# Attention scores: plain fp32 products over eight rows from stacks filled inside SBUF, in place of bfloat16 parts sent through DRAM, with the batch loop unrolled

## The diff under test

q and k stay fp32. Their rows are ordered by group of four heads, and four DMAs copy the 32 rows of each group inside SBUF to 8 rows of `stack`, at partitions 32g to 32g+7. There are two stacks, used by turns. The score products are then fp32 over 8 rows, in row tile g and column tile h. The groups go in the order 0, 2, 1, 3, and the third and fourth wait for the last product of the first and second. The steps `part0` and `split` go on ScalarE and GpSimd. The loop over the batches is a Python loop, so that every turn has its own instructions.

```diff
-PRE_STEPS = ("qk", "part0", "split", "v", "xb")
+PRE_STEPS = ("qk", "v", "xb")
...
-            with eng.Fori(1, B - 2) as i:
+            for i in range(1, B - 2):
                 work(i - 1, i, i + 1, i + 2)
...
-            def store_parts(b):
-                if not is_first(b):
-                    sp.wait_ge(stack_in, STACK * b)
-                    apart(sp)
-                sp.wait_ge(part2_done, b + 1)
-                apart(sp)
-                for dram, n in ((q_dram, PARTS), (k_dram[0:PARTS], PARTS), (k_dram[PARTS:], PARTS - 1)):
-                    sp.dma_start(dram.rearrange("n p t -> p n t"), parts[:, 0:n, 0 if dram is q_dram else 1, :])\
-                        .then_inc(parts_out, 16)
-
-            def stack(b):
-
-                sp.wait_ge(parts_out, PARTS_OUT * b + PARTS_OUT)
-                apart(sp)
-                if not is_first(b):
-                    sp.wait_ge(sc_mm, 4 * b)
-                    apart(sp)
-                one = PARTS * HD
-                q_rows, k_rows = (dram.rearrange("n (d h) t -> (n d) (h t)", h=H) for dram in (q_dram, k_dram))
-                for n in range(PARTS):
-
-                    for dst, src in ((q_stack, q_rows[0:one, :]), (k_stack, k_rows[n * HD:n * HD + one, :])):
-                        sp.dma_start(dst[n * one:(n + 1) * one, :, :].rearrange("p h t -> p (h t)"), src)\
-                            .then_inc(stack_in, 16)
+            def stack_qk(b):
+
+                sp.wait_ge(q_out, b + 1)
+                apart(sp)
+                sp.wait_ge(k_out, b + 1)
+                apart(sp)
+                if b > 1:
+                    sp.wait_ge(sc_mm, 4 * (b - 1))
+                    apart(sp)
+                for g in range(G):
+                    sp.dma_start(stack[b % 2][32 * g:32 * g + HD, :, :, :], qk[32 * g:32 * (g + 1), :, :])\
+                        .then_inc(stack_in, 16)
...
-                    elif step[0] == "part0":
-                        pool.wait_ge(part0_done, bp + 1)
-                        pool.tensor_tensor(rest[:, :, :], qk[:, :, :], parts[:, 0], ALU.subtract).then_inc(rest_done, 1)
-                    elif step[0] == "split":
-                        pool.wait_ge(part1_done, bp + 1)
-                        pool.tensor_tensor(parts[:, 2], rest[:, :, :], parts[:, 1], ALU.subtract).then_inc(part2_done, 1)
...
-                        for g in range(G):
+
+
+                        st = stack[ba % 2]
+                        for place, g in enumerate((0, 2, 1, 3)):
+                            if place > 1:
+                                pe.wait_ge(group_mm, 2 * (4 * ba + t) + place - 1)
+                            r = slice(32 * g, 32 * g + HD)
                             for s in range(SBT):
                                 n = SBT * t + s
-
                                 k0 = W if n == 0 else 0
                                 for h in range(HG):
                                     last = pe.matmul(sc[W * h:W * (h + 1), g, s, k0:2 * W],
-                                                     q_stack[:, HG * g + h, W * n:W * (n + 1)],
-                                                     k_stack[:, HG * g + h, W * (n - 1) + k0:W * (n + 1)],
-                                                     start=True, stop=True, tile_position=(0, W * h))
+                                                     st[r, h, 0, W * n:W * (n + 1)],
+                                                     st[r, h, 1, W * (n - 1) + k0:W * (n + 1)],
+                                                     start=True, stop=True, tile_position=(32 * g, W * h))
+                            if place < 2:
+                                last.then_inc(group_mm, 1)
                         last.then_inc(sc_mm, 1)
```

More of the change, by code:

```diff
@@ L25 @@
 MASKED = -1e30
-PARTS = 3
-ROWS = PARTS * PARTS * HD
 LATE = 5
@@ L44 @@
     ACT=[("scores", 0), ("logits",), ("logits_t",), ("silu", 0), ("exp", 0), ("scores", 1), ("qk",),
-        ("silu", 1), ("part0",), ("exp", 1), ("silu", 2), ("gates_t",), ("scores", 2), ("silu", 3), ("keep",),
-        ("split",), ("exp", 2), ("silu", 4), ("scores", 3), ("silu", 5), ("exp", 3), ("silu", 6), ("silu", 7),
+        ("silu", 1), ("exp", 1), ("silu", 2), ("gates_t",), ("scores", 2), ("silu", 3), ("keep",),
+        ("exp", 2), ("silu", 4), ("scores", 3), ("silu", 5), ("exp", 3), ("silu", 6), ("silu", 7),
         ("heads_t",), ("silu", 8), ("store",), ("v", 0), ("v", 1), ("v", 2), ("x1_t",), ("v", 3)],
@@ L52 @@
         ("pv", 3), ("norm",), ("silu", 7), ("proj",), ("up", 7), ("x1",), ("silu", 8), ("up", 8), ("x1_t",)],
-    POOL=[("scores", 0), ("exp", 0), ("scores", 1), ("part0",), ("exp", 1), ("scores", 2), ("split",),
-        ("exp", 2), ("gate", 1), ("scores", 3), ("gate", 2), ("exp", 3), ("gate", 3), ("norm",), ("gate", 4),
+    POOL=[("scores", 0), ("exp", 0), ("scores", 1), ("exp", 1), ("scores", 2), ("exp", 2), ("gate", 1), ("scores", 3), ("gate", 2), ("exp", 3), ("gate", 3), ("norm",), ("gate", 4),
         ("proj",), ("xb",), ("gate", 5), ("gate", 6), ("gate", 7), ("gate", 8)],
@@ L59 @@
         ("pv", 3), ("heads_t",), ("proj",), ("v",), ("x1_t",)],
-    ACT=[("scores", 0), ("exp", 0), ("scores", 1), ("qk",), ("exp", 1), ("part0",), ("scores", 2), ("split",),
-        ("exp", 2), ("scores", 3), ("exp", 3), ("heads_t",), ("v", 0), ("v", 1), ("v", 2), ("x1_t",), ("v", 3)],
+    ACT=[("scores", 0), ("exp", 0), ("scores", 1), ("qk",), ("exp", 1), ("scores", 2), ("exp", 2), ("scores", 3), ("exp", 3), ("heads_t",), ("v", 0), ("v", 1), ("v", 2), ("x1_t",), ("v", 3)],
     DVE=[("scores", 0), ("exp", 0), ("scores", 1), ("pv", 0), ("exp", 1), ("scores", 2), ("exp", 2),
         ("scores", 3), ("pv", 1), ("exp", 3), ("pv", 2), ("pv", 3), ("proj",), ("x1",), ("x1_t",)],
-    POOL=[("scores", 0), ("exp", 0), ("scores", 1), ("exp", 1), ("part0",), ("scores", 2), ("split",),
-        ("exp", 2), ("scores", 3), ("exp", 3), ("proj",), ("xb",)],
+    POOL=[("scores", 0), ("exp", 0), ("scores", 1), ("exp", 1), ("scores", 2), ("exp", 2), ("scores", 3), ("exp", 3), ("proj",), ("xb",)],
 )
@@ L96, in build @@
     gates_dram = nc.dram_tensor("gates_scratch", [E, N], F32, kind="Internal").ap()
-    q_dram = nc.dram_tensor("q_parts", [PARTS, HD * H, N], BF16, kind="Internal").ap()
-    k_dram = nc.dram_tensor("k_parts", [2 * PARTS - 1, HD * H, N], BF16, kind="Internal").ap()
     ctx = ExitStack()
@@ L136, in build @@
         qk = sb("qk", [128, 2, N])
[L137 to L140, removed]
+        stack = [sb("stack%d" % n, [128, HG, 2, N]) for n in range(2)]
         vbd = sb("vbd", [128, SB, G, HG, HD + 1])
@@ L196, in build @@
         q_mm, q_out = sem("q_mm"), sem("q_out")
-        rest_done = sem("rest_done")
-        part0_done, part1_done, part2_done = sem("part0_done"), sem("part1_done"), sem("part2_done")
-        parts_out = sem("parts_out")
         stack_in = sem("stack_in")
@@ L202, in build @@
         v_mm, v_out = sem("v_mm"), sem("v_out")
-        sc_mm = sem("sc_mm")
+        sc_mm, group_mm = sem("sc_mm"), sem("group_mm")
         own_out = sem("own_out")
@@ L241, in build @@
         CONST_IN = 16 * 13
-        PARTS_OUT = 16 * 3
-        STACK = 16 * 2 * PARTS
+        STACK = 16 * G
         block = ctx.enter_context(nc.Block())
@@ L271, in batch_of @@
             def batch_of(dram, b):
-                return dram[b, :, :] if isinstance(b, int) else dram[bass.ds(b, 1), :, :].rearrange("b r c -> (b r) c")
+                return dram[b, :, :]
             def load_xt(b):
@@ L353, in _ @@
-            store_parts(0)
+            def stack_qk(b):
[5 more added lines that the diff above has]
+                    sp.wait_ge(sc_mm, 4 * (b - 1))
+                    apart(sp)
+                for g in range(G):
+                    sp.dma_start(stack[b % 2][32 * g:32 * g + HD, :, :, :], qk[32 * g:32 * (g + 1), :, :])\
+                        .then_inc(stack_in, 16)
@@ L354, in _ @@
             load_xt(1)
-            stack(0)
+            stack_qk(0)
             load_x(1)
-            store_parts(1)
             load_xt(2)
-            stack(1)
+            stack_qk(1)
             load_x(2)
[L361 to L377, removed]
-                spread_gates(b)
-                store(b - 1)
+            for b in range(B):
+                spread_gates(b)
+                if b + 3 < B:
+                    load_xt(b + 3)
+                if b + 2 < B:
+                    stack_qk(b + 2)
+                if b > 0:
+                    store(b - 1)
+                if b + 3 < B:
+                    load_x(b + 3)
@@ L404, in work @@
                             pool.wait_ge(const_in, CONST_IN)
+                            pool.wait_ge(const_pool, 7)
                         else:
@@ L487, in work @@
                         if not first_pre:
-                            act.wait_ge(rest_done, bp)
+                            act.wait_ge(stack_in, STACK * bp)
```

(2 more changed lines are left out.)

## What the kernel has to compute

```python
# x: (8, 512, 128) fp32; 16 heads of 8 values; window of 32 keys, causal
qkv = x @ qkv_w.T + qkv_b
q, k, v = ...                                   # (B, 16, 512, 8) each
attn = einsum('bhnd,bhmd->bhnm', q, k) * 8 ** -0.5
attn = attn + slopes[:, None, None] * rel       # rel = key - query
attn = where(abs(rel) >= 32, -inf, attn)
attn = where(rel > 0, -inf, attn)
out = einsum('bhnm,bhmd->bhnd', softmax(attn), v)
x = layernorm(x + out @ proj_w.T + proj_b)
# router: top 2 of 16 experts by sigmoid(x @ gate_w + gate_b), weights normalised
# every expert: silu(x @ wg[e]) * (x @ wu[e]) @ wd[e], 128 -> 64 -> 128
x = layernorm(x + shared_mlp(x) + weighted_sum_of_the_two_experts(x))
```

## Where the time went without the edit

| what | before |
|---|---|
| median time | 481.76 us |
| span of the profiled execution | 479.9 us |
| TensorE matmul (PE) busy | 343.9 us (72%), 5352 instructions |
| TensorE weight load (PEld) busy | 268.7 us (56%) |
| VectorE (DVE) busy | 316.9 us (66%) |
| GpSimd (POOL) busy | 233.7 us (49%) |
| ScalarE (ACT) busy | 179.0 us (37%) |
| DMA moved | 55.34 MB |

### Its profile

How to read it: one execution, slowest core, us unless ns; L and a number is a source line. 1 busy time by engine, 2 the same in 40 slices (tenths; PEclk the granted TensorE clock), 3 DMA queues, 4 the chain that set the end, 5 groups by cost and what they waited for, 6 DMA issues and landing times.

```text
span 479.9 us, 13505 instructions
## 1 busy us (share of the span) xinstructions
PE 343.9 (72%) x5352; PEld 268.7 (56%) x5352; DVE 316.9 (66%) x700; ACT 179.0 (37%) x380; POOL 233.7 (49%) x187
## 2 busy tenths in 40 slices
PE   4113563998399777998499949985798767985883
PEld 1003452577267664777377737774576646773572
DVE  0203533985679684987589767978498759776672
ACT  3603224442436153444344353525262533331231
POOL 3303821465627661576436652757158623463082
PEclk9565585899789995999699978998699959997998
DMA  6681175077702982097606870398109720800350
GB/s 194 207 168 34 62 184 111 1 159 204 168 5 59 243 177 75 3 211 198 138 0 142 228 180 0 83 238 172 56 10 255 157 63 5 177 5 20 76 120 27
DMA packets 32029, 55.34 MB, mean 115 GB/s; under 512 B 2880, under 2 KB 20096, under 8 KB 30848
## 3 DMA queue, kind: packets, MB, share of 16 engines
q1 hardware_dynamic: 32000, 54.93, 47.5%
HBM read 44.17 MB, written 10.75 MB: 114 GB/s over the span
## 4 chain that ended last, share of the span: by engine, by line
DMA 39%; DVE 19%; PE 15%; issue 10%; POOL 9%; SPq 5%; ACT 3%; DVEq 0%; POOLq 0%; ACTq 0%
DMA k_stack<-k_parts 25%; DMA k_parts<-parts 14%; PE pd L740 5%; POOL parts L429 4%; SPq L350 3%; DVE ga L617 3%; DVE pt L649 2%; POOL sf L414 2%; DVE sf L639 2%; SPq L335 2%; PE sc L796 2%; POOL p_prev L421 1%; DVE mx L643 1%; DVE y L688 1%; PE m L708 1%
## 5 line engine op out<-in xcount | busy, mean ns | idle before, releaser
L434 POOL TENSOR_TENSOR hid<-hid,gate_rows 128x512 f32<-128x512 f32 x64 | 80.7, 1274 | 48.6 <-DMA gate_rows<-gates_scratch 34.9
L468 ACT ACTIVATE th<-pg 128x512 f32<-128x512 f32 (+1 forms) x72 | 42.9, 596 | 129.2 <-PE pg L710 129.2
L815 PE MATMUL bank<-vbd,p_own 128*32 128x36 f32 x1024 | 62.0, 206 | 26.6 <-POOL p_prev L421 18.1
L414 POOL TENSOR_TENSOR sf<-sf,mx 128x512 f32<-128x512 f32 x32 | 33.5, 1047 | 95.2 <-DVE mx L643 95.2
L815 PEld LDWEIGHTS bank<-vbd,p_own 128*32 128x32 f32 x1024 | 58.2, 116 | 35.5 <-issue 35.4
L421 POOL TENSOR_TENSOR p_prev<-pt,alibi_prev 128x512 f32<-128x512 f32 x32 | 56.2, 1756 | 41.4 <-DVE pt L649 41.4
L740 PEld LDWEIGHTS pd<-wd,hid 128*128 128x128 f32 x512 | 69.2, 207 | 8.9 <-issue 4.3
L740 PE MATMUL pd<-wd,hid 128*128 128x128 f32 x512 | 71.0, 291 | 1.2 <-POOL hid L434 1.2
L819 PE MATMUL bank<-vbd,p_prev 128*32 128x36 f32 x960 | 60.4, 203 | 0.0
L624 DVE SCALAR_TENSOR_TENSOR hid<-ga,pu 128x512 f32<-128x512 f32 (+1 forms) x72 | 49.1, 682 | 15.1 <-PE pu L710 14.1
L819 PEld LDWEIGHTS bank<-vbd,p_prev 128*32 128x32 f32 x960 | 57.1, 117 | 0.0
(11 more groups left out here) (97 smaller groups left out, 643.3 us busy)
## 6 DMA issues: line engine op xcount, KB each, us to landing
gate_rows<-gates_scratch SPq DMA_DIRECT2D x32, 512.0 KB, 8.1
q_stack<-q_parts SPq DMA_DIRECT2D x24, 384.0 KB
k_stack<-k_parts SPq DMA_DIRECT2D x24, 384.0 KB
q_parts<-parts SPq DMA_DIRECT2D x8, 384.0 KB, 8.7
k_parts<-parts SPq DMA_DIRECT2D x8, 384.0 KB, 9.1
xtin<-in_xt SPq DMA_DIRECT2D x8, 256.0 KB, 9.2
xtv<-in_xt SPq DMA_DIRECT2D x8, 256.0 KB, 9.0
xin<-in_x SPq DMA_DIRECT2D x8, 256.0 KB, 9.5
```

The source lines that it names most:

```text
L414: pool.tensor_tensor(flat, flat, mx[:, t % 2, :].rearrange("p (a w) -> p a w", w=1) .broadcast_to([128, G * SBT, W]), ALU.subtract).then_i ...
L434: pool.tensor_tensor(hid[:, j, :], hid[:, j, :], gate_rows[:, j - 1, :], ALU.mult).then_inc(gated, 1)
L468: act.activation(th[0:rows, j % 2, :], pg[0:rows, :], ACT.Tanh, scale=0.5).then_inc(tanh_out, 1)
L815: last = pe.matmul(dst, p_own[:, t % 2, g, s, :], vbd[:, b_, g].rearrange("p h d -> p (h d)"), start=True, stop=(b_ == 0), tile_position=( ...
```

## Measured

Change in run time: +6.5%.

The changed kernel takes 512.98 us (median of 4 runs, 511.87 to 515.54); the kernel before took 481.44 us in the same session (4 runs, 480.88 to 483.01). The ratio is 1.0647, with a 95% interval of 1.0611 to 1.0683: 6.5% slower. In what follows a median is of all runs of a kernel, while a ratio leaves out runs over 1.5% above its fastest.

A forecast was written before the change was run, and what follows sets the result against it. It took TensorE, in order and nearly full, as the bound, beside a loop through memory for the stacks. It summed 482 - 37 - 8 + 22 to some 460 to 464 us and predicted 464, range 448 to 506.

The forecast's parts named there:

- the gain of 45: TensorE's waits over the span: 37 us less for the stacks and 8 us less for GpSimd.
- the price of 22: Score products in fp32: 30 us for longer steps, less 8 us hidden in TensorE's other idle time.
- Removing the wait for the stacks: TensorE's 37.3 us wait for stacks: without the DRAM round trip and with a second stack, nearly all goes, minus 37.
- GpSimd's relief: Ahead of the value products: two subtractions of about 2.15 us leave GpSimd, giving back 5 to 10 us.
- The length of a score step: Score step of 64 products: from 0.94 to about 1.9 us in fp32, 30 us over 32 steps.
- at the same pace per instruction: Score steps: each fp32 product becomes two instructions, each still taking about 15 ns.
- unrolling I count as nothing: Loop over the batches: making it a Python loop was given no cost.
- Hiding part of the price: Longer fp32 score steps: say 8 us of the 30 us hidden in TensorE's other idle time.
- The rival, that it ends slower: Score products: fp32 pairs hold back the next tile, step some 3.5 us, about 500 us in all; slower given 0.38.

## Looking back

### Why the prediction was wrong

The prediction was 464 us, in a range of 448 to 506; the kernel took 513.0 us, 6.5% more than before, on the other side and outside the range.

**The main cause.** Each fp32 score product is two instructions, and TensorE does not get its instructions as fast as it now uses them up in dense stretches. With the scores in bfloat16 and everything else as changed, the kernel took 452.8 us; with each of those bfloat16 products merely issued twice, it took 500.0 us; in fp32 it took 513.0 us. So 47 of the 60 us between come with the doubled number of instructions, and 13 with fp32 in place of bfloat16. Of the 47, some 15 us are the second issues themselves (0.48 us more in each of 32 steps at full clock, an estimate). The rest is the work of gaps in which TensorE waited for the next block of 16 KB of instructions and of products that ran at the low clock. Between the traces of these two kernels (spans of 445.3 and 498.0 us) the busy time of the scores rose by 20.6 us, that of the other products by 22.0, the gaps by 27.8 (7.5 to 35.3), and all other waits fell by 16.8, which adds up to the 53 us between the spans within 1 us. How much of the clock's part the gaps themselves cause was not separated.

The forecast was a sum: 482 us, less 37 for the stacks and 8 for GpSimd, plus 22 for fp32 (30 for longer steps less 8 hidden), which makes 459 us, though it was given as 460 to 464. By the run with bfloat16 scores the gain of 45 was 29 (482.0 to 452.8), and the price of 22 was 60 (452.8 to 513.0).

**Removing the wait for the stacks: the wait went, the gain was put too high.** TensorE's wait for them was to go almost whole, minus 37 us. It went from 37.3 to 2.8 us. GpSimd's relief was put at 5 to 10 us; TensorE's wait for it fell by 11.6 us (18.1 to 6.5) in the fp32 kernel. But put to the test without fp32, with score products as long as before (26.9 us of busy time against 26.6), this half of the change gained 29 us (482.0 to 452.8) and not 45. There TensorE did not wait for stacks at all; its wait for GpSimd fell by 5.4 us (to 12.7), but a wait of 7.7 us for ScalarE (its tile `vbd`) had come and the gaps had grown from 4.1 to 7.5 us.

**The length of a score step: near the mark by luck.** It was put at 1.9 us, with a pace of 15 ns for each instruction kept. The pace was read from steps of 0.94 us, which ran at the low clock (granted clock 0.50); in the same turn a step at full clock took 0.69 us, 10.8 ns for each product. In fp32 a step takes 1.73 us at full clock (13.5 ns for each instruction) and 2.50 us at the low one, which is 2.5 and 2.7 times as long and not twice. So "at the same pace per instruction" does not hold, and 1.9 us is neither of the two. Over 32 steps the busy time rose by 39.2 us (26.6 to 65.8), where the sum had 30. The Trainium skill (TensorEngine Tiling (Array Packing), section Tiling Modes) says that tiles run their loads and products in parallel; the trace agrees, since fp32 value products, eight in a row in one column tile, take about 60 ns each for 36 columns, and score products of 64 columns 27 ns each across the tiles.

**What failed: pricing only the time of an instruction and not its delivery.** A step of scores was to double "at the same pace per instruction", with "unrolling I count as nothing". A score step in fp32 is 128 products and 128 weight loads, a whole block of 16 KB, used up in 1.73 us, and blocks start no faster than one in 3.2 us, mostly 3.6 or more. Where such a step and a step of value products stand close together, TensorE runs dry: 33.3 us of gaps in place of 4.1. Products the change did not touch took 20.3 us more than before. They are as fast as before at either clock, but 98 us of their time in place of 58 fell into stretches at 1.2 GHz. Some of these follow a gap (after one of 2.4 us the granted clock was 0.60 in the next 4.1 us); others were there before and were then spent waiting.

**Unrolling: small, and no cure in its absence.** On the kernel before it costs 3.4 us (485.6 against 482.2). On the fp32 kernel, putting the loops back (with one stack, and nops that carry its waits) made 522.8 us: the loop's instructions were then fetched anew in each turn (65 blocks against 21), with gaps of 2.7 to 3.4 us at the jump back. The unrolled kernel with the same stack and nops took 505.1 us (495.0 to 506.1). In bfloat16 the same loop needed no fetches in mid-run and took 449.7 us.

**Hiding part of the price: not refuted.** 8 us of longer steps were to vanish in TensorE's other idle time. All of its waits together fell from 127.7 to 99.5 us, with the new gaps of 33.3 us inside. Without gaps and stacks they fell from 86.3 to 63.4 us, of which GpSimd's relief is 11.6, so 11 us of other idle time were filled. Whether longer steps or the gaps filled them the trace does not tell; the wait for VectorE ahead of the last transposes did not shrink (28.3 to 27.8). The price that these 8 us were taken off was what was wrong.

**The rival, that it ends slower: right in direction, with another mechanism.** It had the two instructions of a product hold back the next tile, a step of 3.5 us and 500 us in all. The steps show no such blocking: 1.73 us at full clock, 27 ns for each product where it had 55. That its 500 us lie near the 513 measured is luck.

What stays open: why the unrolled kernel with one stack and nops is 7 to 18 us faster than the changed one. Its instructions stand otherwise against the edges of blocks, but that was not tried.

### What to carry to other kernels

Count instructions as well as their time: when a change multiplies small products on TensorE (fp32 takes two instructions for each), look at how many microseconds one block of 16 KB, here about 126 loads and as many products, lasts in the densest stretch, not on average (8.7 us here, and still 33.3 us of gaps); below about 4 us the engine can run dry. Gaps put down to "issue" at distances that are multiples of one number of instructions, with blocks of the instruction queue landing just before they end, are the sign. A gap can cost more than its length, since the products behind it may run at the low clock. Read the clock of a row before its pace is carried over: here the same step took 0.69 or 0.94 us. If such a kernel must stay, the same data movement with fewer, cheaper products (here bfloat16, if its precision is enough) gets the gain that the copy inside SBUF has to give.

### What the runs showed of the hardware

- Instruction delivery can bound TensorE: in all the runs, blocks of 16 KB started 3.0 us apart at the least, and in the changed kernel TensorE went on 1.2 to 1.8 us after a block had landed (19 of 20 gaps over 0.5 us).
- A loop whose body is small keeps its instructions (0 or 1 blocks in 90 us in bfloat16); with some 1850 loads and products a turn in place of 1338, every turn fetched them again (nine blocks a turn), and the jump back cost 2.7 to 3.4 us.
- Small products in several tiles overlap in fp32 too: at full clock 27 ns for a product of 8 rows and 64 columns (two instructions), over four row and four column tiles.
- A score step of the same kernel took 0.69 us at a granted clock of 1.00 and 0.94 us at 0.50 in bfloat16, 1.73 and 2.50 us in fp32.
